# Last stage of a ViT-plus-mixture-of-experts kernel: down projection written row by row, bias added a stage earlier, one add moved to GpSimd

## Chip, cores and metric

The kernel runs on one core of a Trainium2 chip. The metric is device time in microseconds (us) of one execution, the median of three runs. Engines are named as the profile names them: PE is TensorE (matmul) and PEld its weight load, DVE is VectorE, ACT is ScalarE, POOL is GpSimd, SP is the engine whose queue issues most of the DMAs.

## What is computed

The patch tokens of 128 images (64 patches each and one class token, 128 features) go through a windowed attention and then through a block with 16 experts (two per token), a shared expert and a last feed-forward. Only the end of it matters here:

```python
h = layer_norm(x, ln_in_g, ln_in_b)                       # x: normalised tokens
...
mix = jnp.einsum('bse,ebsd->bsd', comb, ey)               # two experts of each token, weighted
shared = (jax.nn.silu(h @ sw1 + sb1) @ sw2 + sb2) * SHARED_SCALE
moe_out = mix + shared
fh = layer_norm(moe_out, ff_ln_g, ff_ln_b)
ff_out = jax.nn.silu(fh @ ff_w1 + ff_b1) @ ff_w2 + ff_b2
return x + moe_out + ff_out                               # and the caller adds its own residual
```

All of it is float32. The residual that the kernel carries (`r_res`) is the caller's residual plus x.

## The kernel before

There are 8320 tokens: 65 tiles of 128, worked off in 16 groups of four tiles (512 tokens) and a 17th group of one tile (the class tokens). The stages follow one another: patches, attention and routing (to about 510 us of the profiled execution); the expert stage with 80 tiles of 256 rows (to about 797 us); the rest of the shared expert (to about 840 us); and the last stage, which this change is about. Every engine has its instruction stream written out by hand, with semaphores between engines; the order in the code is the order in which each engine works, and an engine that waits holds up all that stands behind it in its stream.

In the last stage one turn of the loop (`step3(q)`) does this on each engine:

- PE: `ff_up(q)` (12 matmuls of 512 columns, L1603), `t_out3(q-1)` (four transposes of the finished output back to rows, L1396), `t_z(q+1)` (four transposes of the next group's normalised rows, L1396), `ff_down(q)` (four matmuls of 512 columns in float32, the weights `fw2_t` stationary, L1619; each float32 matmul shows as two records). The output of `ff_down` is feature by token, so that it has to be transposed before it can be added to rows.
- ACT: `ff_silu(q)` (L795), `z_in(q+1)` (two copies of the transposed rows with scale and bias, L800 and L801), `ff_out(q)` (a copy out of PSUM with the bias `fb2`, L810).
- DVE: `norm(q+1)` (statistics to variance, L1298 and L1301, then the residual add `r_res += moe`, L1303), `z_out(q+1)` (four normalising instructions, L985, which wait for GpSimd's `rstd`), `out3(q-1)` (transposed output plus residual, L1319), `mix0(q+2)` (L1270, writes the buffer `moe` anew), `h4_low(q+1)` (L1307, waits for ACT's L801), `mix1(q+2)` (L1270) and `mix_stats(q+2)` (L1291).
- POOL: `norms3`: waits for the variance and raises it to the power -1/2 (L845, 128x4 elements). It does nothing else in this stage.
- SP: loads expert outputs (`load_gat`), stores finished groups (`store_out`, after `out3`).

In the expert stage the loop `step2` takes 80 tiles; on DVE each tile has `rows_out` (L1215, L1218), `split_rows` (L1232 to L1237, waits for ACT's L764) and `split_w1` (L1225, L1227). SP loads one group of the residual into `r_res` per four tiles, behind the loads of those tiles.

Of the kernel before, what the change touches and what calls it, by code (L numbers as in the profile page):

```python
# [28 lines left out]
P = 128  # L29
D = 128  # L30
# [78 lines left out]
def build(nc, consts, x, tok_w, tok_b, cls_tok, pos, w_c, ln_g, ln_b, r_w, r_b, ew1, eb1, ew2, eb2,  # L109
          sw1, sb1, sw2, sb2, f_g, f_b, fw1, fb1, fw2, fb2, out):  # L110
    with ExitStack() as ctx:
# [23 lines left out]
        spare = sb("spare", [P, 1])  # L135
        cols = sb("cols", [P, V_END])
        sbq = sb("sbq", [P, D])
        pos_t = sb("pos_t", [P, D])


# [51 lines left out]
        oF = carve(GTOK)  # L192
# [90 lines left out]
        def tiles_of(b, w=D):  # L283
# [59 lines left out]
        ffd_done, oF_ready, tout3_done, out_ready, out_stored = (  # L343
            sem("ffd_done"), sem("oF_ready"), sem("tout3_done"), sem("out_ready"), sem("out_stored"))
# [4 lines left out]
        DVE_STEPS, DVE_STEPS3 = A_STEPS + R_STEPS, 3  # L349

        def bc(ap, shape):
            return ap.to_broadcast(shape)
# [20 lines left out]
        def col(n):  # L373
            return cols[:, n:n + 1]
# [35 lines left out]
        def _(sp):  # L410
# [109 lines left out]

            sp.wait_ge(r_free, 16 * (GROUPS + 1))
            sp.wait_ge(hT_free, 16 * (GROUPS + 1))
            for dst, src in ((fw1_t, fw1), (fw2_t, fw2.rearrange("(c p) d -> p c d", p=P))):
                sp.dma_start(dst, src).then_inc(w3_loaded, 16)
            load_ht(EARLY)
            load_ht(EARLY + 1)
            with sp.Fori(1, 1 + GROUPS) as i:
                for n in range(4):
                    expert_loads(i * 4 + n, 4 + n)
                sp.dma_start(r_res[:, bass.ds(i * GTOK - GTOK, GTOK)].rearrange("p (t d) -> p t d", t=GT),  # L530
                             r_dram[:, bass.ds(i * GT - GT, GT)]).then_inc(r_loaded, 16)
# [48 lines left out]
        def _(act):  # L580
# [227 lines left out]
            def ff_out(q, nt=GT):  # L808
                act.wait_ge(ffd_done, q + 1)
                act.activation(oF[:, 0:nt * P], bank[4][:, 0:nt * P], ACT.Identity, bias=col(V_FB2)).then_inc(oF_ready, 1)  # L810

            ht_high(EARLY)
            ht_high(EARLY + 1)
            for i in range(EARLY, EARLY + 3):
# [7 lines left out]
            def step3(q, k, h, z1=GT, now=GT):  # L822
                ff_silu(q, q * EC, now)
                if z1:
                    z_in(q + 1, z1)
                ff_out(q, now)

            groups(act, 0, GROUPS - 2, step3)
            one(step3, GROUPS - 2)
# [4 lines left out]
        @block.gpsimd  # L834
        def _(pool):
            pool.memset(neghalf[:, :], -0.5).then_inc(neghalf_set, 1)
            pool.wait_ge(neghalf_set, 1)
            for n in range(8):
                zero_gap(pool, *POOL_GAPS[n], gap_zeroed_pool)
            pool.wait_ge(wp_t, W_TILES)  # L840
            zero_gap(pool, *POOL_GAPS[8], gap_zeroed_pool)
            pool.wait_ge(gap_zeroed_pool, len(POOL_GAPS))
            def rstd(var_ready, n, dst, var, ready):
                pool.wait_ge(var_ready, n)
                pool.tensor_tensor(dst, var, neghalf[:, 0:var.shape[1]], ALU.pow).then_inc(ready, 1)  # L845

            pool.wait_ge(memset_done, 1)
            for u in range(2):
                at = E * CAP + u * EROWS
                pool.dma_start(z_rows[at:at + EROWS].rearrange("(p h) d -> p h d", p=P), zsrc).then_inc(z_free[u], 16)  # L850
            rstd(cls_var, 1, rstd1[:, 0:1], var1[:, 0:1], cls_rstd)

            def scatter(r, k, nt=GT):

                pool.wait_ge(z_ready, r + 1)
                pool.wait_ge(pos_ready, r + 1)
                plain(pool)
                for t in range(nt):
                    for s in range(TOPK):
                        n = t * TOPK + s  # L860
                        pool.indirect_dma_start(z_rows, bass.IndirectOffsetOnAxis(posg[k][:, n:n + 1], 0),  # L861
                                                z[k][:, t], None).then_inc(z_free[k], 16)

            def norms(g):
                rstd(var1_ready, g + 1, rstd1[:, :], var1[:, :], rstd1_ready)
                rstd(var2_ready, g + 1, rstd2[:, :], var2[:, :], rstd2_ready)

            def step(g, k, h):
                norms(g)
                scatter(g - 1, 1 - k)  # L870

            norms(0)
            norms(1)
            scatter(0, 0, 1)
            groups(pool, 2, GROUPS, step)
            rstd(var2_ready, GROUPS + 1, rstd2[:, :], var2[:, :], rstd2_ready)
            scatter(GROUPS - 1, 1)
            scatter(GROUPS, 0)


            def store_y(j, n):
# [19 lines left out]
            with pool.Fori(2, GROUPS + 1) as q:  # L901
                norms3(q)


        @block.vector
        def _(dve):
# [345 lines left out]
            split_w1(1, 1, 0)  # L1252
            for j in range(4):
                step2(j, j)
            dve.wait_ge(w3_loaded, 32)
            tlink(dve.tensor_copy(fw1h, fw1_t))
            dve.tensor_tensor(fw1l, fw1_t, fw1h, ALU.subtract).then_inc(fw_parts, 1)
            with dve.Fori(1, EXPERT_TILES // 4 - 1) as i:
                for n in range(4):
                    step2(i * 4 + n, 4 + n, i - 1)  # L1260
            for j in range(EXPERT_TILES - 4, EXPERT_TILES + 1):
                step2(j, j)

# [30 lines left out]
            def norm(q, nt=GT):  # L1294
# [7 lines left out]
                res = r_res[:, bass.ds(q * GTOK, nt * D)].rearrange("p (t d) -> p t d", t=nt)  # L1302
                dve.tensor_tensor(res, res, moe[:, 0:nt], ALU.add).then_inc(dve_step3, 1)  # L1303

            def h4_low(q, nt=GT):
                dve.wait_ge(h4T_ready, q + 1)
# [2 lines left out]
            def z_out(q, nt=GT):  # L1309
# [4 lines left out]
                step_of(q, 3)  # L1314

            def out3(q, nt=GT):
                dve.wait_ge(tout3_done, q + 1)
                res = r_res[:, bass.ds(q * GTOK, nt * D)].rearrange("p (t d) -> p t d", t=nt)
                dve.tensor_tensor(res, tiles_of(7)[:, 0:nt], res, ALU.add).then_inc(out_ready, 1)  # L1319

            def step3(q, k, h_, out=GT, m1=GT, m2=GT):

# [2 lines left out]
                    norm(q + 1, m1)  # L1325
                    z_out(q + 1, m1)
                if out:
                    out3(q - 1, out)
                if m2:
                    mix0(q + 2, k, h_ + 1, m2)  # L1330
                if m1:
# [38 lines left out]
            out3(GROUPS, 1)  # L1370


        @block.tensor
        def _(pe):
# [247 lines left out]
            def t_out3(q, nt=GT):  # L1622
                pe.wait_ge(oF_ready, q + 1)
                pe.wait_ge(out_ready, q + 1)
                transposes(lambda t: bank[7][:, t * P:(t + 1) * P], lambda t: oF[:, t * P:(t + 1) * P], nt, tout3_done)

            pe.wait_ge(w3_loaded, 32)
# [10 lines left out]
            sh_down(GROUPS)  # L1638
            pe.wait_ge(shr_ready, GROUPS + 1)

            def step3(q, k, h, out=True, z1=GT, now=GT):

                ff_up(q, now)
                if out:
                    t_out3(q - 1)
                if z1:
                    t_z(q + 1, z1)
                ff_down(q, now)

            step3(0, 0, 0, out=False)  # L1650
# [3 lines left out]
            t_out3(GROUPS, 1)  # L1654


# [23 lines left out]
```

## Time and profile before

| | us |
|---|---|
| median of three runs | 981.6 |
| the three runs | 980.67, 981.6, 985.46 |
| the profiled execution: its time | 984.36 |
| the profiled execution: its span, first to last instruction | 982.5 |
| busy in the span: PE, DVE, ACT, POOL | 879.5, 685.4, 578.1, 429.5 |
| mean granted TensorE clock (share of full) | 0.97 |

The span is one execution; its time has 1.86 us around it and lies 2.76 us above the median. Busy shares are averages over stages with different limits, so the argument goes by the rows of two stages, not by these totals.

### The profile page before, as it was taken

To read this page: it belongs to the slowest core of one execution; us is meant where nothing else is said; L and a number is where in the kernel's file an instruction comes from. 1 tells how busy PE (TensorE), PEld (TensorE's weight loads), DVE (VectorE), ACT (ScalarE), POOL (GpSimd) and SP (SyncE) were. 2 spreads that over 40 slices of the span, in tenths; PEclk is the share of its full clock that TensorE was granted. 3 is DMA by queue.
4 is the path that set the end of the run, shared out by engine and by line. 5 is a ranking of instruction groups with operands and counts; after the bars stand their busy time and mean duration, and the time that the engine had idled before them with its cause. 6 is when DMAs were issued, how large, how long until landed. Compare 5 with 4: busy or idle time off the path is not lost.

```text
span 982.5 us, 21483 instructions
## 1 busy us (share of the span) xinstructions
PE 879.5 (90%) x5474; PEld 750.4 (76%) x5474; DVE 685.4 (70%) x2305; ACT 578.1 (59%) x1016; POOL 429.5 (44%) x357
## 2 busy tenths in 40 slices
PE   1798999999999999998709999999999978988885
PEld 1687878888888888886609999999999967655553
DVE  8458778787888878877616676676766745678872
ACT  2555676766766666667505555566656544555553
POOL 7012345555555555553533655666656630111110
PEclk9799999999999999999959999999999998999998
DMA  9999999999888888422278888888888832133321
GB/s 225 226 227 214 226 238 247 243 248 239 228 228 223 225 229 226 128 78 90 75 212 253 243 251 248 247 249 247 253 237 242 230 127 68 36 95 95 95 77 39
DMA packets 193770, 186.89 MB, mean 190 GB/s; under 512 B 16397, under 2 KB 168170, under 8 KB 193482
## 3 DMA queue, kind: packets, MB, share of 16 engines
q1 hardware_dynamic: 182064, 165.64, 63.7%
q0 software_dynamic: 9376, 19.42, 5.9%
q10 hardware_dynamic: 2298, 1.46, 0.6%
q8 instruction: 12, 0.20, 0.1%
q14 instruction: 20, 0.16, 0.1%
HBM read 150.42 MB, written 36.04 MB: 190 GB/s over the span
## 4 chain that ended last, share of the span: by engine, by line
PE 54%; issue 19%; DVE 13%; DMA 5%; POOL 5%; SPq 2%; ACT 1%; DVEq 0%; POOLq 0%; ACTq 0%
PE bank L1391 19%; PE bank L1575 13%; PE bank L1564 11%; POOL rstd L845 3%; PE bank L1396 3%; DMA region<-in_x 2%; PE bank L1553 2%; DVE xh L985 1%; PE bank L1405 1%; PE bank L1413 1%; DMA y_tok<-region,dsti 1%; PE bank L1427 1%; DVE st L976 1%; DVE region L912 1%; POOL region L390 1%
## 5 line engine op out<-in xcount | busy, mean ns | idle before, releaser
L1391 PE MATMUL bank<-xf,wp 128*128 128x256 f32 x1280 | 311.4, 389 | 1.4 <-ACT xf L623 1.4
L1391 PEld LDWEIGHTS bank<-xf,wp 128*128 128x128 f32 x1280 | 233.7, 189 | 42.1 <-ACT xf L623 1.7
L845 POOL TENSOR_TENSOR rstd<-var,neghalf 128x4 f32<-128x4 f32 (+2 forms) x51 | 95.2, 1866 | 361.0 <-DVE var L994 148.8
L886 POOL DMA_INDIRECT y_tok<-region,dsti x160 | 168.0, 1050 | 130.4 <-DVE region L1218 91.6
L774 ACT ACTIVATE region<-bank,cols 128x256 f32<-128x256 f32 x320 | 135.0, 478 | 116.3 <-PE bank L1564 116.3
L623 ACT ACTIVATE xf<-region 128x1024 f32<-128x1024 f32 x160 | 174.4, 1136 | 2.5 <-PE bank L1391 2.5
L861 POOL DMA_INDIRECT z_rows<-z,posg x130 | 149.1, 1147 | 37.6 <-issue 37.6
L1575 PE MATMUL bank<-region 128*128 128x128 f32 x1280 | 155.8, 275 | 0.0
L1575 PEld LDWEIGHTS bank<-region 128*128 128x128 f32 x1280 | 149.9, 192 | 0.0
L1564 PE MATMUL bank<-parts 128*128 128x256 f32 x960 | 135.1, 290 | 2.4 <-DVE parts L1237 1.2
L1564 PEld LDWEIGHTS bank<-parts 128*128 128x128 f32 x960 | 120.4, 191 | 3.8 <-issue 3.2
L912 DVE COPY region<-region 32x1792 f32<-32x1792 f32 x96 | 104.5, 1089 | 22.5 <-DMA region<-in_x 19.9
L1232 DVE CAST parts<-region 128x256 fp32r<-128x256 f32 x80 | 23.5, 294 | 59.2 <-ACT region L764 38.5
L1619 PE MATMUL bank<-region 128*128 128x512 f32 (+1 forms) x136 | 58.6, 574 | 0.0
L1227 DVE TENSOR_TENSOR parts<-region,parts 128x512 fp32r<-128x512 f32 x80 | 55.7, 697 | 2.7
L1603 PE MATMUL bank<-parts,wparts 128*128 128x512 f32 (+1 forms) x204 | 54.6, 416 | 0.5 <-DVE region L1016 0.5
L1553 PE MATMUL bank<-cst,region 128*128 128x128 f32 x160 | 31.4, 279 | 21.2 <-DMA region<-z_rows 21.2
L764 ACT ACTIVATE region<-bank,cols 128x256 f32<-128x256 f32 x80 | 45.2, 565 | 8.8 <-PE bank L1553 8.8
L1603 PEld LDWEIGHTS bank<-parts,wparts 128*128 128x128 f32 x204 | 37.5, 188 | 15.1 <-issue 7.7
L795 ACT ACTIVATE region<-bank,cols 128x512 f32<-128x512 f32 (+1 forms) x68 | 45.1, 670 | 3.5 <-PE bank L1603 3.4
L1396 PE MATMUL bank<-cst,region 128*128 128x128 f32 x130 | 21.0, 284 | 24.9 <-DVE region L985 24.4
L1225 DVE CAST parts<-region 128x512 fp32r<-128x512 f32 x80 | 34.1, 426 | 12.2 <-DMA region<-in_L_ffn_ew 11.8
(181 smaller groups left out, 1236.1 us busy)
## 6 DMA issues: line engine op xcount, KB each, us to landing
region<-in_x SPq DMA_DIRECT2D x384, 196.0 KB
region<-in_L_ffn_ew SPq DMA_DIRECT2D x160, 256.0 KB
region<-z_rows SPq DMA_DIRECT2D x80, 130.0 KB
region<-y_tok SPq DMA_DIRECT2D x16, 512.0 KB, 5.9
out<-region SPq DMA_DIRECT2D x65, 64.0 KB
ht_dram<-hT SPq DMA_DIRECT2D x16, 256.0 KB, 4.7
r_dram<-rr SPq DMA_DIRECT2D x16, 256.0 KB, 4.2
region<-ht_dram SPq DMA_DIRECT2D x16, 256.0 KB, 3.3
```

Source lines behind the costliest of these rows:

```text
L623: ins = act.activation(xquad[i].rearrange("p q t j -> p t q j"), src[:, :, 4 * i:4 * i + 4].rearrange("p t (q j) -> p t q j", j=2), ACT.Copy)
L774: act.activation(ehT[n % 2][:, c], bank[1 + c][:, 0:EROWS], ACT.Silu, bias=bias[c])\
L845: pool.tensor_tensor(dst, var, neghalf[:, 0:var.shape[1]], ALU.pow).then_inc(ready, 1)
L861: pool.indirect_dma_start(z_rows, bass.IndirectOffsetOnAxis(posg[k][:, n:n + 1], 0), z[k][:, t], None).then_inc(z_free[k], 16)
L886: pool.indirect_dma_start(y_tok, bass.IndirectOffsetOnAxis(dsti[n % 2][:, i:i + 1], 0), yout[n % 2][:, i], None).then_inc(y_free[n % 2], 16)
L912: dve.tensor_copy(dst, src).then_inc(block_moved, 1)
L1227: dve.tensor_tensor(w1l[n % 2], w1b[n % 4], w1h[n % 2], ALU.subtract).then_inc(w1l_ready, 1)
L1391: ins = pe.matmul(out_cols, wp[:, s], cols_in, start=s == 0, stop=s == MAIN - 1)
L1564: ins = pe.matmul(bank[1 + c][:, 0:EROWS], w[n % 2][:, c * P:(c + 1) * P], v[n % 2], start=i == 0, stop=i == len(terms) - 1)
L1575: ins = pe.matmul(bank[5 + n % 2][:, i * P:(i + 1) * P], ehT[n % 2][:, c, i * P:(i + 1) * P], w2b[n % 4][:, c], start=c == 0, stop=c == EC ...
L1603: ins = pe.matmul(dst, w[:, c * P:(c + 1) * P], v[:, 0:nt * P], start=i == 0, stop=i == len(terms) - 1)
L1619: ins = pe.matmul(bank[4][:, 0:nt * P], fw2_t[:, c], ffs[:, c, 0:nt * P], start=c == 0, stop=c == EC - 1)
```

## The change

What it does:

- `ff_down(q, k)` is turned round: the activations `ffs` are stationary, 128 tokens at a time, and the weights `fw2_t` stream, so that each of 16 matmuls of 128 columns writes rows of tokens. The output lands in one of two PSUM banks (4 and 7, in turn).
- `ff_out` on ACT and `t_out3` on PE are gone, with the buffer `oF`. `out3` on DVE reads the output of `ff_down` in PSUM and adds the residual.
- The bias `fb2` is added to the residual rows on DVE in the expert stage (`fb2_rows`, one 128x512 add per group, after the first of every four tiles), from a copy spread over all partitions (`fbq`, one more DMA of 64 KB). SP loads the residual group ahead of the four tiles instead of behind them. The loop of the expert stage on DVE is cut to 16 turns, the last two turns are written out.
- The add `r_res += moe` moves from DVE to POOL, right behind the power. `mix0(q+2)`, which writes `moe` anew, waits for it (`res_ready`), and so does `out3`.

```diff
@@ expert stage, SP
-            for dst, src in ((fw1_t, fw1), (fw2_t, fw2.rearrange("(c p) d -> p c d", p=P))):
+            for dst, src in ((fw1_t, fw1), (fw2_t, fw2.rearrange("(c p) d -> p c d", p=P)),
+                             (fbq[:, :], fb2.partition_broadcast(P))):
...
@@ ACT, step3
-                ff_out(q, now)
...
@@ POOL
-            def norms3(q):
+            def norms3(q, nt=GT):
 
                 rstd(var4_ready, q + 1, rstd1[:, :], var1[:, :], rstd4_ready)
+                res = r_res[:, bass.ds(q * GTOK, nt * D)].rearrange("p (t d) -> p t d", t=nt)
+                pool.tensor_tensor(res, res, moe[:, 0:nt], ALU.add).then_inc(res_ready, 1)
...
@@ DVE, expert stage
+            def fb2_rows(g, nt=GT):
+
+                dve.wait_ge(r_loaded, g * 16 + 16)
+                res = r_res[:, bass.ds(g * GTOK, nt * D)].rearrange("p (t d) -> p t d", t=nt)
+                dve.tensor_tensor(res, res, bc(fbq[:, :].unsqueeze(1), [P, nt, D]), ALU.add)
...
@@ DVE, mix0
                     dve.wait_ge(z4_ready, q)
+                    dve.wait_ge(res_ready, q)
...
@@ PE
-            def ff_down(q, nt=GT):
-
+            def ff_down(q, k, nt=GT):
+
+                if not (isinstance(q, int) and q == 0):
+                    pe.wait_ge(out_ready, q)
                 for c in range(EC):
                     pe.wait_ge(u_used, q * EC + c + 1)
-                    ins = pe.matmul(bank[4][:, 0:nt * P], fw2_t[:, c], ffs[:, c, 0:nt * P], start=c == 0, stop=c == EC - 1)
+                    for t in range(nt):
+                        ins = pe.matmul(bank[FFD_BANK[k]][:, t * P:(t + 1) * P], ffs[:, c, t * P:(t + 1) * P], fw2_t[:, c],
+                                        start=c == 0 and t == 0, stop=c == EC - 1 and t == nt - 1)
```

How the streams stand at the two places. On POOL, one turn of the loop of the last stage before:

```order
L901 UNCONDITIONAL_BRANCH
L901 ISA
L845 TENSOR_TENSOR rstd<-var,neghalf 128x4
L901 REGISTER_ALU
L901 COMPARE_AND_BRANCH
```

and POOL after (L842 is the same power, L896 the new add on `r_res` and `moe`, which both lie in the tensor `region`):

```order
L900 UNCONDITIONAL_BRANCH
L900 ISA
L842 TENSOR_TENSOR rstd<-var,neghalf 128x4
L896 ISA
L896 TENSOR_TENSOR region<-region 128x512
L900 REGISTER_ALU
L900 COMPARE_AND_BRANCH
```

The add stands directly behind the power, with a register instruction (ISA) and no wait between them.

On DVE, from the statistics of the next group to the output add, one turn before (L1303 is the residual add, L985 `z_out`, L1319 `out3`):

```order
L1298 BN_AGGR mv<-st 128x2 x4
L1282 REGISTER_ALU
L1301 TENSOR_SCALAR var1<-mv 128x4
L1303 ISA
L1303 TENSOR_TENSOR region<-region 128x512
L985 TENSOR_SCALAR region<-region,mv,rstd1 128x128 x4
L1282 REGISTER_ALU
L1319 ISA
L1319 TENSOR_TENSOR region<-bank7,region 128x512
```

and after (L1314 is the variance, L1330 `out3`):

```order
L1311 BN_AGGR mv<-st 128x2 x4
L1295 REGISTER_ALU
L1314 TENSOR_SCALAR var1<-mv 128x4
L985 TENSOR_SCALAR region<-region,mv,rstd1 128x128 x4
L1330 ISA
L1330 TENSOR_TENSOR region<-bank7,region 128x512
```

The residual add has left the place between the variance and `z_out`; the rest keeps its order.

## Rows read from the trace of the kernel before

**Rows 1.** Stretches: us, busy PE PEld DVE ACT POOL, PEclk, DMA share, GB/s.

```profile
640.00:740.00 100.00, 98.76 (x862) 98.53 (x862) 68.43 (x202) 58.44 (x152) 60.80 (x58) 1.00 0.84 245
840.60:970.06 129.46, 115.24 (x442) 72.47 (x442) 97.85 (x356) 76.65 (x111) 22.45 (x16) 1.00 0.27 78
```

**Rows 2.** Instructions in order of time, one turn: start us, us, engine, line, operation.

```profile
865.91 0.17 DVE L1301 TENSOR_SCALAR var<-mv 128x4 f32<-128x4 f32 x1
866.05 0.69 DVE L1303 TENSOR_TENSOR region<-region 128x512 f32 x1
866.16 1.45 POOL L845 TENSOR_TENSOR rstd<-var,neghalf 128x4 f32<-128x4 f32 x1 [6.84 <-DVE var L1301]
...
867.65 1.12 DVE L985 TENSOR_SCALAR region<-region,mv,rstd 128x128 f32<-128x128 f32 x4 [0.90 <-POOL rstd L845]
868.67 0.69 DVE L1319 TENSOR_TENSOR region<-bank,region 128x512 f32 x1
...
868.82 0.66 PE L1396 MATMUL bank<-cst,region 128*128 128x128 f32 x4 [1.01 <-DVE region L985]
...
869.27 1.14 DVE L1270 SCALAR_TENSOR_TENSOR region<-region,w_all 128x128 f32<-128x128 f32 x4
...
870.19 0.77 ACT L801 ACTIVATE parts<-bank,cols 128x512 fp32r<-128x512 f32 x1
...
870.99 0.69 DVE L1307 TENSOR_TENSOR parts<-region,parts 128x512 fp32r<-128x512 f32 x1 [0.58 <-ACT parts L801]
...
874.20 0.17 DVE L1301 TENSOR_SCALAR var<-mv 128x4 f32<-128x4 f32 x1
```

**Rows 3.** Same view elsewhere: the power on POOL beside other DVE instructions.

```profile
424.78 1.09 DVE L912 COPY region<-region 32x1792 f32<-32x1792 f32 x1
424.84 1.93 POOL L845 TENSOR_TENSOR rstd<-var,neghalf 128x4 f32<-128x4 f32 x1 [6.14 <-DVE var L994]
...
963.70 0.28 DVE L1303 TENSOR_TENSOR region<-region 128x128 f32<-128x128 f32 x1
...
963.86 1.01 POOL L845 TENSOR_TENSOR rstd<-var,neghalf 128x4 f32<-128x4 f32 x1 [5.26 <-DVE var L1301]
```

**Rows 4.** Same view, start of the kernel: memsets on POOL, copies on DVE.

```profile
0.88 12.62 POOL L390 MEMSET region<- 32x1792 f32 x8
...
10.32 1.34 DVE L925 COPY zeros<-cst 128x4 f32<-128x4 f32 x1
```

**Rows 5.** DVE groups by form: busy us, mean ns of one, idle before.

```profile
L985 DVE TENSOR_SCALAR region<-region,mv,rstd 128x128 f32<-128x128 f32 x65 | 18.2, 344 | 15.4 <-POOL rstd L845 15.4
...
L969 DVE TENSOR_SCALAR vcls<-rr,cst 128x128 f32<-128x128 f32 x1 | 0.3, 286 | 0.0
...
L1303 DVE TENSOR_TENSOR region<-region 128x128 f32<-128x128 f32 x1 | 0.3, 282 | 0.0
...
L1001 DVE TENSOR_SCALAR sbq<-sbq 128x128 f32<-128x128 f32 x1 | 0.2, 221 | 0.0
```

**Rows 6.** Chain of waits, POOL and its sequencer (POOLq) in one turn.

```profile
849.61 0.07 POOL rstd L845
...
849.79 0.04 POOLq L901
```

**Rows 7.** PE in order of time, shared expert: 16 records of 128 columns.

```profile
799.73 1.95 PE L1464 MATMUL bank<-region,xf 128*128 128x128 f32 x16
801.43 1.63 PE L1453 MATMUL bank<-parts,wparts 128*128 128x512 f32 x6
```

**Rows 8.** Chain of waits, end of the kernel.

```profile
973.30 0.38 ACT region L810
...
974.09 0.29 DVE region L1319
```

**Rows 9.** Waits of 540 to 780: who for whom, total us, times, longest.

```profile
DVE parts L1232 <- ACT region L764: 30.7, 51, 0.9
...
PE bank L1564 <- DVE parts L1237: 1.2, 1, 1.2
```

More of the change, by code:

```diff
@@ L137, in build @@
         sbq = sb("sbq", [P, D])
+        fbq = sb("fbq", [P, D])
         pos_t = sb("pos_t", [P, D])
@@ L191, in build @@
         h4T = carve(GTOK)
-        oF = carve(GTOK)
         ffs = carve(EC * GTOK).rearrange("p (c r) -> p c r", c=EC)
@@ L342, in build @@
             sem("var4_ready"), sem("rstd4_ready"), sem("z4_ready"), sem("tz_done"), sem("h4T_ready"))
-        ffd_done, oF_ready, tout3_done, out_ready, out_stored = (
-            sem("ffd_done"), sem("oF_ready"), sem("tout3_done"), sem("out_ready"), sem("out_stored"))
+        ffd_done, res_ready, out_ready, out_stored = (
+            sem("ffd_done"), sem("res_ready"), sem("out_ready"), sem("out_stored"))
         wait_carried = sem("wait_carried")
@@ L348, in build @@
         FF_BANK = (0, 1, 2, 3)
-        DVE_STEPS, DVE_STEPS3 = A_STEPS + R_STEPS, 3
+        FFD_BANK = (4, 7)
+        DVE_STEPS, DVE_STEPS3 = A_STEPS + R_STEPS, 2
         def bc(ap, shape):
@@ L527, in _ @@
             with sp.Fori(1, 1 + GROUPS) as i:
+                sp.dma_start(r_res[:, bass.ds(i * GTOK - GTOK, GTOK)].rearrange("p (t d) -> p t d", t=GT),
+                             r_dram[:, bass.ds(i * GT - GT, GT)]).then_inc(r_loaded, 16)
                 for n in range(4):
                     expert_loads(i * 4 + n, 4 + n)
-                sp.dma_start(r_res[:, bass.ds(i * GTOK - GTOK, GTOK)].rearrange("p (t d) -> p t d", t=GT),
-                             r_dram[:, bass.ds(i * GT - GT, GT)]).then_inc(r_loaded, 16)
             sp.dma_start(r_res[:, PATCH_TILES * D:], r_dram[:, PATCH_TILES]).then_inc(r_loaded, 16)
@@ L806, in ff_silu @@
                     silu3(n + c, FF_BANK[c], ffs[:, c], col(V_FB1 + c), nt * P)
-            def ff_out(q, nt=GT):
-                act.wait_ge(ffd_done, q + 1)
-                act.activation(oF[:, 0:nt * P], bank[4][:, 0:nt * P], ACT.Identity, bias=col(V_FB2)).then_inc(oF_ready, 1)
             ht_high(EARLY)
@@ L893, in _ @@
                     store_y(i * 2 + n, n)
-            def norms3(q):
+            def norms3(q, nt=GT):
                 rstd(var4_ready, q + 1, rstd1[:, :], var1[:, :], rstd4_ready)
+                res = r_res[:, bass.ds(q * GTOK, nt * D)].rearrange("p (t d) -> p t d", t=nt)
+                pool.tensor_tensor(res, res, moe[:, 0:nt], ALU.add).then_inc(res_ready, 1)
             for q in range(2):
                 norms3(q)
-            with pool.Fori(2, GROUPS + 1) as q:
+            with pool.Fori(2, GROUPS) as q:
                 norms3(q)
+            norms3(GROUPS, 1)
         @block.vector
@@ L1254, in _ @@
                 step2(j, j)
-            dve.wait_ge(w3_loaded, 32)
+            dve.wait_ge(w3_loaded, 48)
             tlink(dve.tensor_copy(fw1h, fw1_t))
             dve.tensor_tensor(fw1l, fw1_t, fw1h, ALU.subtract).then_inc(fw_parts, 1)
-            with dve.Fori(1, EXPERT_TILES // 4 - 1) as i:
+            def fb2_rows(g, nt=GT):
+                dve.wait_ge(r_loaded, g * 16 + 16)
+                res = r_res[:, bass.ds(g * GTOK, nt * D)].rearrange("p (t d) -> p t d", t=nt)
+                dve.tensor_tensor(res, res, bc(fbq[:, :].unsqueeze(1), [P, nt, D]), ALU.add)
+            with dve.Fori(1, 1 + GROUPS) as i:
                 for n in range(4):
                     step2(i * 4 + n, 4 + n, i - 1)
+                    if n == 0:
+                        fb2_rows(i - 1)
+            for i in range(1 + GROUPS, EXPERT_TILES // 4 - 1):
+                for n in range(4):
+                    step2(i * 4 + n, i * 4 + n)
+            fb2_rows(GROUPS, 1)
             for j in range(EXPERT_TILES - 4, EXPERT_TILES + 1):
@@ L1301, in norm @@
                 dve.tensor_scalar(var1[:, 0:nt], mv[:, 0:nt, 1], EPS, None, ALU.add).then_inc(var4_ready, 1)
-                res = r_res[:, bass.ds(q * GTOK, nt * D)].rearrange("p (t d) -> p t d", t=nt)
-                dve.tensor_tensor(res, res, moe[:, 0:nt], ALU.add).then_inc(dve_step3, 1)
             def h4_low(q, nt=GT):
@@ L1313, in z_out, with out3 @@
                 normalise(z4, moe, mv, rstd1, nt).then_inc(z4_ready, 1)
-                step_of(q, 3)
-            def out3(q, nt=GT):
-                dve.wait_ge(tout3_done, q + 1)
+            def out3(q, k, nt=GT):
+                dve.wait_ge(res_ready, q + 1)
+                dve.wait_ge(ffd_done, q + 1)
                 res = r_res[:, bass.ds(q * GTOK, nt * D)].rearrange("p (t d) -> p t d", t=nt)
-                dve.tensor_tensor(res, tiles_of(7)[:, 0:nt], res, ALU.add).then_inc(out_ready, 1)
+                dve.tensor_tensor(res, tiles_of(FFD_BANK[k])[:, 0:nt], res, ALU.add).then_inc(out_ready, 1)
             def step3(q, k, h_, out=GT, m1=GT, m2=GT):
@@ L1327, in step3 @@
                 if out:
-                    out3(q - 1, out)
+                    out3(q - 1, 1 - k, out)
                 if m2:
@@ L1369, in _ @@
             step3(GROUPS, 0, GROUPS // 2, m1=0, m2=0)
-            out3(GROUPS, 1)
+            out3(GROUPS, 0, 1)
         @block.tensor
@@ L1613, in ff_up @@
                     in_parts(bank[FF_BANK[c]][:, 0:nt * P], c, ((fw1h, h4h), (fw1h, h4l), (fw1l, h4h)), nt)
-            def ff_down(q, nt=GT):
+            def ff_down(q, k, nt=GT):
+                if not (isinstance(q, int) and q == 0):
+                    pe.wait_ge(out_ready, q)
                 for c in range(EC):
                     pe.wait_ge(u_used, q * EC + c + 1)
-                    ins = pe.matmul(bank[4][:, 0:nt * P], fw2_t[:, c], ffs[:, c, 0:nt * P], start=c == 0, stop=c == EC - 1)
+                    for t in range(nt):
+                        ins = pe.matmul(bank[FFD_BANK[k]][:, t * P:(t + 1) * P], ffs[:, c, t * P:(t + 1) * P], fw2_t[:, c],
+                                        start=c == 0 and t == 0, stop=c == EC - 1 and t == nt - 1)
                 ins.then_inc(ffd_done, 1)
[L1622 to L1627, printed above, removed]
+            pe.wait_ge(w3_loaded, 48)
             pe.wait_ge(fw_parts, 1)
@@ L1639, in _, with step3 @@
             pe.wait_ge(shr_ready, GROUPS + 1)
-            def step3(q, k, h, out=True, z1=GT, now=GT):
+            def step3(q, k, h, z1=GT, now=GT):
                 ff_up(q, now)
-                if out:
-                    t_out3(q - 1)
                 if z1:
                     t_z(q + 1, z1)
-                ff_down(q, now)
-            step3(0, 0, 0, out=False)
+                ff_down(q, k, now)
+            step3(0, 0, 0)
             groups(pe, 1, GROUPS - 1, step3)
```

1 line of the change is left out of this document (removed).

## The prediction, made before the changed kernel was run

> **What bounds the kernel now.** I first read the busy shares by stretch [rows 1]. In the expert stage TensorE is busy for 98.76 of 100 us, so only what makes TensorE wait costs anything there. In the last stage it is busy for 115.24 of 129.46 us, at full clock: it waits in every turn. So I read one turn in order of time [rows 2]. It repeats every 874.20 - 865.91 = 8.29 us. TensorE stands still for 1.01 us of it, in front of the transposes of the next group, and waits for VectorE's L985. L985 has waited 0.90 us for GpSimd's power. The reader is to follow a ring: VectorE writes the variance (865.91), GpSimd raises it (866.16 to 867.61), VectorE normalises (867.65 to 868.77), TensorE transposes (868.82), ScalarE copies twice (the second until 870.96), VectorE's L1307 starts at 870.99, then the second half of the mixing, the statistics and the next variance. Every link starts within about 0.15 us of the end of the one before. The last stage is bound by the latency of this ring, not by an engine.
>
> What lies off the ring costs nothing as long as its cover holds: the residual add L1303 (866.05 to 866.74) runs while GpSimd works; L1319 and the first half of the mixing (868.67 to 870.41) run while TensorE and ScalarE work, and 0.58 us of waiting follow them. ScalarE's copy L810 and TensorE's transposes of the output are off the ring too.
>
> **The change part by part.**
>
> *Transposes and copy gone.* They give nothing per turn: TensorE's wait of 1.01 us grows instead. The exception is the end of the kernel, where nothing covers them: the copy starts at 973.30 and the last output add at 974.09 [rows 8]; that add now starts where the copy did. -0.8 us, once.
>
> *Down projection turned round.* 32 records of 128 columns instead of 8 of 512. A chain of the same form with activations stationary takes (801.43 - 799.73)/16 = 0.106 us a record, weight loads hidden [rows 7], so 32 take 3.4 us; they stream as many columns as the eight did. TensorE's turn of 8.29 - 1.01 = 7.28 us [rows 2] loses the output's transposes (0.66, as the other four) and is not the bound: 0 us. The two banks in turn take the wait for `out_ready` off it: the add it waits for is a turn old.
>
> *The power without the residual add beside it.* L1303 looks hidden, but it isn't free. The power takes 1.93 us when a VectorE copy of 1.09 us starts just before it, 1.45 beside the 0.69 us residual add, 1.01 beside one of 0.28 us [rows 2, 3]. In all three it ends 0.87 to 0.90 us after the VectorE instruction ends (426.77 - 425.87, 867.61 - 866.74, 964.87 - 963.98). So GpSimd is held until VectorE's instruction is done. With the add gone the power should take 1.0 us, as in the shortest row: -0.44 us of the ring per turn; -0.58 if it shrank to 0.87.
>
> *The add on GpSimd.* It stands behind the power without a wait, and GpSimd's sequencer goes on 0.18 us after it has started the power (849.79 against 849.61 [rows 6]), so the add is ready when the power ends and starts at once, as the eight memsets did that ran without a gap (12.62 us [rows 4]). VectorE's L985 comes 0.04 us after the power's end. The question is whether the add then holds L985. Two rows say so. L985 is of VectorE's fast kind: with a single tensor 128x128 takes 0.221 us, with two tensors 0.282, and each per-partition scalar adds 0.06 (0.286 with one, L985's 0.344 with two) [rows 5]. The copies are single-tensor instructions too, and such a copy, of four elements, took 1.34 us at the start of the kernel while GpSimd's memsets ran [rows 4]; an instruction of that size takes 0.17 [rows 2]. A GpSimd instruction thus holds such a VectorE instruction nearly for its own length, as VectorE held the power.
>
> How long is the add? No row shows one. A memset of 1792 elements takes 12.62/8 = 1.58 us, 0.88 ns an element [rows 4]. The add moves 512 elements three times, two in and one out. If the three overlap it takes 0.45 us, one after the other 1.35, with 0.1 more to start 1.45; two reads in turn and the write beside them make 0.9 + 0.1 = 1.0 us. I take 1.0, since two operands of one instruction are the nearest to two memset passes. So the ring gains +1.0 and loses 0.44: +0.56 us a turn. It counts for 16 groups: the first one stands alone before the loop, in a stretch where TensorE only waits for it, and 15 in turns; the class tokens' group has a small add and slack. 16 x 0.56 = +9.0 us.
>
> The Trainium skill (GPSIMD Engine Reference, "Elementwise — side-by-side cycle accounting") gives 4497 ns for such an add of 2048 elements; my estimate from it is 1.12 us for 512, by which this term would be 16 x 0.68 = +10.9 us. No run here shows it yet.
>
> The same skill (SBUF — State Buffer, "SBUF: two separate sides") says that the port pair of VectorE and GpSimd is locked by whichever instruction starts first, for its whole length, and that an add with two SBUF inputs on VectorE counts only against a GpSimd instruction that reads SBUF. That agrees with the power's waits beside the residual add [rows 2, 3], and it speaks against this change, which takes away the lesser collision and makes a longer one.
>
> *The bias adds in the expert stage.* 16 x 0.69 = 11 us of VectorE. Cover: ahead of L1232 VectorE waits for ScalarE 51 times, 30.7 us in total, 0.60 us each [rows 9], and the add stands right before L1232. 0.09 us is left over per add, and TensorE has waited for VectorE only once (1.2 us) in 240 us. In tiles where VectorE runs late and has no such wait the add shows in part. I take +0.5 us; bounds 0 and 16 x 0.15 = 2.4. If the cover were gone altogether it would be 11 us. The extra DMA and the earlier residual loads go through SP ahead of the tiles' loads; a residual load has always come once in four tiles, so only the first shift counts: 0, at most 0.5.
>
> *Sum.* +9.0 - 0.8 + 0.5 = +8.7 us. On the profiled execution: 982.5 + 8.7 = 991.2 of span, 993.1 with the 1.86 us around it. That execution lay 2.76 us above the median; the median becomes 981.6 + 8.7 = 990.3 us.
>
> **The rivals.**
>
> *L985 goes first, or isn't held: faster.* If the four instructions of L985 get in before the add, the add runs from 868.77 on and ends 1.0 us later; the first half of the mixing, which now waits for it, starts at 869.8 instead of 869.27, and its 0.58 us of slack just take that. The ring keeps the 0.44: 16 x -0.44 - 0.8 + 0.5 = -7.3 us, 974.3. With an add of 1.45 us the mixing would give back 0.4 of it, 981. For: VectorE's four stand in a row and could keep the add out. Against: [rows 4, 6], GpSimd is ready first. Chance 0.22.
>
> *A short add: no change.* From a hold of 0.44 us on the change costs; at 0.45 to 0.7 us it comes to 0 to +4 us, 981 to 986. For: the lower bound. Against: two operands. Chance 0.15.
>
> *TensorE becomes the bound: slower still.* If each record took twice its 0.106 us, since weight loads showed or the longer wait let the clock fall by half, TensorE would need 7.28 - 0.66 + 3.4 = 10.0 us a turn: 16 x 1.7 - 0.3 = +27 us, 1009. It decides from 5.1/32 = 0.16 us a record on. Against: [rows 7], and the full clock over waits of 1 us [rows 1, 2]; for: the wait grows. Chance 0.05.
>
> **How the numbers follow.** The forecast (the add holds L985) has 0.58: 990.3 us, with its own range from a hold of 0.7 us (16 x 0.26 - 0.3 = +3.9, 985.5) to 1.45 (16 x 1.01 - 0.8 + 2.4 = +17.8, 999.4). The rivals have 0.22, 0.15 and 0.05. For 8 in 10 the range must reach into the faster rival: 974 to 997 leaves out its lower end and the forecast's upper end. Half a per cent, 4.9 us, is about what a measurement of this kernel can tell from no change. Slower than 986.5: 0.55 of the forecast and the 0.05, 0.60. Within: the rest of the forecast, the short add and the faster rival's upper end, 0.03 + 0.13 + 0.05 = 0.21. Faster than 976.7: 0.19.
>
> **What would show it.** In the changed profile the power takes 1.0 us instead of 1.45 (right: the old add held it). One of L985's four instructions shows 1.2 us or more, or starts late, and TensorE's wait ahead of the transposes grows from 1.01 to above 2 us (right: the new add holds it); if all four stay at 0.344 and the mixing starts later instead, the faster rival is right. The turn is 8.85 us, or 7.85. The 16 records of the new down projection still stand 0.106 us apart. The expert stage keeps its length within a microsecond. I am wrong in the main if the turn gets shorter.

## The result, and the profile after

The changed kernel takes 992.01 us (median of ten runs, 990.01 to 994.06), the kernel before 984.43 us in the runs beside it (ten, 980.67 to 987.35, the three shown above among them). The ratio is 1.0079, 95% interval 1.006 to 1.0099: slower by 7.6 us. The profiled execution of the changed kernel took 994.85 us with a span of 993.0.

Busy time by stretch, the expert stage and 14 turns of the last stage of the changed kernel (us, busy PE PEld DVE ACT POOL, PEclk, DMA share, GB/s); it answers to [rows 1]:

```profile
640.00:740.00 100.00, 98.82 (x861) 98.34 (x860) 72.58 (x207) 58.35 (x150) 61.37 (x58) 1.00 0.84 245
845.17:968.37 123.20, 98.73 (x677) 86.68 (x676) 95.77 (x321) 59.17 (x85) 31.59 (x28) 1.00 0.28 79
```

The expert stage is as it was: TensorE fills 98.82 of 100 us, VectorE carries 4 us more per 100 (the bias adds). In the last stage TensorE is busy for 98.73 of 123.20 us, at full granted clock, less than before: the stage still waits for its ring.

The changed kernel in order of time (start us, us, engine, line, operation): the first variance of the loop, one turn that answers to [rows 2], and the end. L842 is the power, L896 the new add, L1330 the output add, L1633 the down projection, L1614 the up projection.

```profile
845.17 0.17 DVE L1314 TENSOR_SCALAR var<-mv 128x4 f32<-128x4 f32 x1
...
880.38 0.17 DVE L1314 TENSOR_SCALAR var<-mv 128x4 f32<-128x4 f32 x1
880.63 1.02 POOL L842 TENSOR_TENSOR rstd<-var,neghalf 128x4 f32<-128x4 f32 x1 [6.54 <-DVE var L1314]
881.62 1.26 POOL L896 TENSOR_TENSOR region<-region 128x512 f32 x1
881.69 2.05 DVE L985 TENSOR_SCALAR region<-region,mv,rstd 128x128 f32<-128x128 f32 x4 [1.13 <-POOL rstd L842]
...
883.80 0.66 PE L1407 MATMUL bank<-cst,region 128*128 128x128 f32 x4 [1.80 <-DVE region L985]
...
884.29 3.74 PE L1633 MATMUL bank<-region 128*128 128x128 f32 x32
...
885.97 0.69 DVE L1318 TENSOR_TENSOR parts<-region,parts 128x512 fp32r<-128x512 f32 x1 [0.58 <-ACT parts L803]
...
889.18 0.17 DVE L1314 TENSOR_SCALAR var<-mv 128x4 f32<-128x4 f32 x1
...
968.37 0.17 DVE L1314 TENSOR_SCALAR var<-mv 128x4 f32<-128x4 f32 x1
...
975.77 3.00 PE L1614 MATMUL bank<-parts,wparts 128*128 128x512 f32 x12
978.61 0.27 PE L1407 MATMUL bank<-cst,region 128*128 128x128 f32 x1
978.71 3.73 PE L1633 MATMUL bank<-region 128*128 128x128 f32 x32
982.20 1.54 PE L1614 MATMUL bank<-parts,wparts 128*128 128x128 f32 x12
...
984.79 0.29 DVE L1330 TENSOR_TENSOR region<-bank,region 128x128 f32<-128x128 f32 x1 [1.55 <-PE bank L1633]
```

The reader is to see the power at 1.02 us instead of 1.45, the add starting the moment the power ends (881.62), and the four instructions of L985 taking 2.05 us instead of 1.12. TensorE's wait ahead of the transposes has grown from 1.01 to 1.80 us. One turn is 889.18 - 880.38 = 8.80 us; over 14 turns, (968.37 - 845.17)/14 = 8.80. The same view of the kernel before, the same two variances and its end:

```profile
841.14 0.17 DVE L1301 TENSOR_SCALAR var<-mv 128x4 f32<-128x4 f32 x1
...
956.97 0.17 DVE L1301 TENSOR_SCALAR var<-mv 128x4 f32<-128x4 f32 x1
...
963.33 3.31 PE L1603 MATMUL bank<-parts,wparts 128*128 128x512 f32 x12
966.48 0.71 PE L1396 MATMUL bank<-cst,region 128*128 128x128 f32 x5
967.02 3.60 PE L1619 MATMUL bank<-region 128*128 128x512 f32 x8
970.06 1.85 PE L1603 MATMUL bank<-parts,wparts 128*128 128x128 f32 x12
971.75 0.62 PE L1396 MATMUL bank<-cst,region 128*128 128x128 f32 x4
972.21 1.06 PE L1619 MATMUL bank<-region 128*128 128x128 f32 x8
```

Its 14 turns take (956.97 - 841.14)/14 = 8.27 us each. So a turn has lost 0.53 us.

Which of L985's four instructions was held, and how long the add is, stands in the view by line of the changed kernel (count: shortest/median/longest in ns, first and last start):

```profile
L985 DVE TENSOR_SCALAR region<-region,mv,rstd x65: 333/336/1317, 816.8 to 976.9; 128x128 f32<-128x128 f32 x65
L896 POOL TENSOR_TENSOR region<-region x17: 452/1264/1295, 816.8 to 976.8; 128x512 f32 x14, 128x512 f32<-128x512 f32 x2, 128x128 f32<-128x128 f32 x1
```

The first of the four takes up to 1.317 us (1.286 in the turn above); in that turn the others take 0.334 to 0.336.

The end of the changed kernel in the chain of waits, which answers to [rows 8]:

```profile
982.45 1.29 PE bank L1614 x12
983.74 0.96 PE bank L1633 x8
...
984.79 0.29 DVE region L1330
```

No copy and no transpose is left between the last matmul and the last add. From the start of the up projection of the last full group to the last output add it was 974.09 - 963.33 = 10.76 us, and is 984.79 - 975.77 = 9.02.

Where the span went, from these two executions: it is 993.0 - 982.5 = 10.5 us longer. 2.9 of that lie ahead of the expert stage, where no code changed (its first matmul started at 510.96 and now at 513.89; it moves by some us from kernel to kernel). The other 7.6 are: 8.4 for the 15 turns from the up projection of group 0 to that of group 15, 0.8 on the way from the expert stage to the first of them (the hold of the first group lies there), and 0.3 in the expert stage; taken back are 1.74 at the end and 0.2 in the last store. 7.6 is also the difference of the two medians.

### The profile page after: what moved, and what is told of

It reads as the page before. It is cut to its first block and busy times, and to the rows that moved or that the text cites. A ratio compares the mean times of both kernels' runs of the same rounds, so it can differ in the third digit from the quotient of the medians.

```text
span 993.0 us, 22078 instructions
## 1 busy us (share of the span) xinstructions
PE 878.7 (88%) x5793; PEld 778.4 (78%) x5793; DVE 699.9 (70%) x2305; ACT 567.2 (57%) x999; POOL 444.6 (45%) x374
## 5 line engine op out<-in xcount | busy, mean ns | idle before, releaser
L842 POOL TENSOR_TENSOR rstd<-var,neghalf 128x4 f32<-128x4 f32 (+2 forms) x51 | 88.6, 1738 | 359.5 <-DVE var L994 151.3
L1586 PE MATMUL bank<-region 128*128 128x128 f32 x1280 | 155.8, 275 | 0.0
L1586 PEld LDWEIGHTS bank<-region 128*128 128x128 f32 x1280 | 149.9, 192 | 0.0
L1633 PE MATMUL bank<-region 128*128 128x128 f32 x520 | 60.9, 275 | 0.0
L1633 PEld LDWEIGHTS bank<-region 128*128 128x128 f32 x520 | 59.4, 192 | 0.1
L1614 PE MATMUL bank<-parts,wparts 128*128 128x512 f32 (+1 forms) x204 | 49.6, 392 | 0.5 <-DVE region L1016 0.5
L1564 PE MATMUL bank<-cst,region 128*128 128x128 f32 x160 | 31.4, 279 | 20.6 <-DMA region<-z_rows 20.6
L985 DVE TENSOR_SCALAR region<-region,mv,rstd 128x128 f32<-128x128 f32 x65 | 33.5, 573 | 19.2 <-POOL rstd L842 19.2
L1407 PE MATMUL bank<-cst,region 128*128 128x128 f32 x65 | 11.2, 295 | 37.1 <-DVE region L985 37.1
```

The costliest lines, as they stand in the source:

```text
L1586: ins = pe.matmul(bank[5 + n % 2][:, i * P:(i + 1) * P], ehT[n % 2][:, c, i * P:(i + 1) * P], w2b[n % 4][:, c], start=c == 0, stop=c == EC ...
L1614: ins = pe.matmul(dst, w[:, c * P:(c + 1) * P], v[:, 0:nt * P], start=i == 0, stop=i == len(terms) - 1)
L1633: ins = pe.matmul(bank[FFD_BANK[k]][:, t * P:(t + 1) * P], ffs[:, c, t * P:(t + 1) * P], fw2_t[:, c], start=c == 0 and t == 0, stop=c == E ...
```

## The experiments

H is the theory of the prediction: the add, queued right behind the power, holds VectorE's normalising instructions for nearly its own length, and the power was held by the old add. The rival W says that the price is the mixing's wait for GpSimd, or a fixed cost of a second GpSimd instruction, wherever it stands. The first four kernels ran beside the kernel before, which took 981.99 us there (median of 23 runs).

**The add put back on VectorE.** All else of the change stays.

```diff
@@ POOL, norms3
-                res = r_res[:, bass.ds(q * GTOK, nt * D)].rearrange("p (t d) -> p t d", t=nt)
-                pool.tensor_tensor(res, res, moe[:, 0:nt], ALU.add).then_inc(res_ready, 1)
@@ DVE, norm, behind the variance
+                res = r_res[:, bass.ds(q * GTOK, nt * D)].rearrange("p (t d) -> p t d", t=nt)
+                dve.tensor_tensor(res, res, moe[:, 0:nt], ALU.add).then_inc(res_ready, 1)
```

> The changed kernel with one part undone: the residual add is back on VectorE, between the variance and L985; everything else of the change stays. Theory H (GpSimd's add, queued behind the power, holds VectorE's L985): the power is long again (1.45 us), L985 is not held (1.12 us), the turn falls from 8.80 to 8.29 us; 16 x -0.51 = -8 us against the changed kernel. Against the kernel before that leaves the end of the kernel (-0.8) and the bias rows (+0.3): -0.5 us, no change. Rival P (the turn is longer because of the turned-round down projection, its waits or the bias rows): the turn stays at 8.8 us and the time at +0.8% against before.

It took 980.24 us, ratio 0.9971 (0.9952 to 0.9989). In order of time:

```profile
871.97 0.69 DVE L1314 TENSOR_TENSOR region<-region 128x512 f32 x1
872.10 1.43 POOL L842 TENSOR_TENSOR rstd<-var,neghalf 128x4 f32<-128x4 f32 x1 [6.83 <-DVE var L1312]
873.56 1.12 DVE L983 TENSOR_SCALAR region<-region,mv,rstd 128x128 f32<-128x128 f32 x4 [0.90 <-POOL rstd L842]
```

The power is back at 1.43 us, the four normalising instructions at 1.12, the turn at 8.27. So the transposes, the copy, the turned matmuls and the bias adds together cost no time in a turn; the whole loss is the move of the add. The kernel is 1.75 us faster than before, more than expected. Its trace puts that at the end of the kernel: from the up projection of the last full group to the last output add it takes 9.03 us, where the kernel before takes 10.76.

**The add alone moved.** The kernel before, with only GpSimd's add.

```diff
@@ POOL, norms3 of the kernel before
                 rstd(var4_ready, q + 1, rstd1[:, :], var1[:, :], rstd4_ready)
+                res = r_res[:, bass.ds(q * GTOK, nt * D)].rearrange("p (t d) -> p t d", t=nt)
+                pool.tensor_tensor(res, res, moe[:, 0:nt], ALU.add).then_inc(res_ready, 1)
@@ DVE, norm
-                res = r_res[:, bass.ds(q * GTOK, nt * D)].rearrange("p (t d) -> p t d", t=nt)
-                dve.tensor_tensor(res, res, moe[:, 0:nt], ALU.add).then_inc(dve_step3, 1)
```

> The kernel before with one part done alone: the residual add on GpSimd behind the power, with the wait of the mixing for it; down projection, copy, transposes and bias as before. Theory H: power 1.01 us, L985's four 2.06 us, turn 8.80 us; 16 x 0.51 = +8.2 us against before, nothing given back at the end of the kernel: ratio 1.008. Rival P: turn 8.29 us, ratio 1.000.

991.72 us, ratio 1.009 (1.006 to 1.012). In order of time:

```profile
881.79 1.01 POOL L846 TENSOR_TENSOR rstd<-var,neghalf 128x4 f32<-128x4 f32 x1 [6.54 <-DVE var L1306]
...
882.78 1.26 POOL L900 TENSOR_TENSOR region<-region 128x512 f32 x1
882.84 2.06 DVE L989 TENSOR_SCALAR region<-region,mv,rstd 128x128 f32<-128x128 f32 x4 [1.12 <-POOL rstd L846]
```

The same three numbers and the same turn (8.80 us) as in the full change: this one edit carries the whole of it.

**The add behind the normalising instructions.** One wait on GpSimd lets VectorE go first.

```diff
@@ POOL, norms3
                 rstd(var4_ready, q + 1, rstd1[:, :], var1[:, :], rstd4_ready)
+                pool.wait_ge(z4_ready, q + 1)
```

> The changed kernel, GpSimd waits for L985 to be done before its add. Theory H: power 1.01 us, L985's four 1.12 us; the add of 1.26 us starts where L985 ends and the first half of the mixing waits for it: it ends 0.3 us after ScalarE's copy instead of 0.58 before it, so the turn is 8.29 - 0.44 + 0.3 = 8.15 to 8.2 us, 16 x -0.1 - 0.5 = -2 us against before, ratio 0.997 to 0.999. Rival W (what costs is that the mixing waits for the add, not that L985 is held): the wait is longer here, so the turn should be above 8.80 us and the time above the changed kernel's.

982.49 us, ratio 1.0004 (0.9984 to 1.0025). The turn is 8.51 us, not the 8.15 to 8.2 expected. In order of time:

```profile
869.97 1.01 POOL L842 TENSOR_TENSOR rstd<-var,neghalf 128x4 f32<-128x4 f32 x1 [4.87 <-DVE var L1315]
871.02 1.11 DVE L986 TENSOR_SCALAR region<-region,mv,rstd 128x128 f32<-128x128 f32 x4 [1.13 <-POOL rstd L842]
...
872.34 1.27 POOL L897 TENSOR_TENSOR region<-region 128x512 f32 x1 [1.35 <-DVE region L986]
...
873.97 1.14 DVE L1283 SCALAR_TENSOR_TENSOR region<-region,w_all 128x128 f32<-128x128 f32 x4 [1.23 <-POOL region L897]
875.03 0.69 DVE L1319 TENSOR_TENSOR parts<-region,parts 128x512 fp32r<-128x512 f32 x1
```

H's part holds: with VectorE first, L986 takes 1.11 us, and the turn is shorter than 8.80 although the mixing now waits 1.23 us for GpSimd. W would have had it no shorter than 8.80. What was missed is the time of two handoffs: the add starts 0.21 us after L986 ends (872.34 against 872.13), and the mixing 0.36 us after the add ends (873.97 against 873.61). ScalarE's second copy ended at 874.33, but L1319 starts only at 875.03, 0.70 us late, and the ring pays nearly all of that (8.51 against the 7.85 of the next kernel, whose mixing doesn't come late).

**The output add in the power's shadow, the residual add behind the normalising instructions, both on VectorE.** If a VectorE instruction that reads PSUM doesn't hold the power, this has neither collision.

```diff
@@ POOL: the add is gone, as above
@@ DVE, step3
                     norm(q + 1, m1)
-                    z_out(q + 1, m1)
                 if out:
                     out3(q - 1, 1 - k, out)
+                if m1:
+                    z_out(q + 1, m1)
+                    res_add(q + 1, m1)
```

> The changed kernel with the residual add on VectorE again, but behind L985, and the output add (PSUM and SBUF operands) moved ahead of L985, under the power. Theory H: the output add has one SBUF operand and does not hold the power (in the kernel before, a power of 8 columns took 1.64 us beside such an add and 1.67 beside nothing), so the power takes 1.01 us, L985's four 1.12 us, and VectorE has as much off the ring as before; the turn is 8.29 - 0.44 = 7.85 us, 16 x -0.44 - 0.5 = -7.5 us against before, ratio 0.992 to 0.993: faster than both kernels. Rival S (any VectorE add under the power holds it): power 1.45 us, turn 8.29 us, ratio 0.999 to 1.000.

972.59 us, ratio 0.9897 (0.9864 to 0.993): 9.4 us faster than the kernel before, and so faster than both. In order of time:

```profile
877.93 1.01 POOL L842 TENSOR_TENSOR rstd<-var,neghalf 128x4 f32<-128x4 f32 x1 [6.85 <-DVE var L1312]
877.98 0.69 DVE L1332 TENSOR_TENSOR region<-bank,region 128x512 f32 x1
878.97 1.12 DVE L983 TENSOR_SCALAR region<-region,mv,rstd 128x128 f32<-128x128 f32 x4 [0.29 <-POOL rstd L842]
...
880.00 0.69 DVE L1316 TENSOR_TENSOR region<-region 128x512 f32 x1
```

The power takes 1.01 us with a 0.69 us add beside it, the normalising instructions 1.12. Which of the two starts first doesn't matter here: in the turn shown it is the power, in the one before the add (870.05 against 870.08), and the power takes 1.01 us in all turns. The turn is 7.85 us, as expected: 0.42 less than before, nearly the power's 0.43. Sixteen groups at 0.42 are 6.7 us, and the end of the kernel gives 1.74 more, as with the add put back; together 8.5 of the 9.4. The 0.992 to 0.993 expected lie at the upper end of the interval.

**Half the add.** If the hold is the add's length, it shrinks with it. This kernel leaves out the residual add for two tiles of each group of four.

```diff
@@ POOL, norms3
-                res = r_res[:, bass.ds(q * GTOK, nt * D)].rearrange("p (t d) -> p t d", t=nt)
-                pool.tensor_tensor(res, res, moe[:, 0:nt], ALU.add).then_inc(res_ready, 1)
+                na = min(nt, 2)
+                res = r_res[:, bass.ds(q * GTOK, na * D)].rearrange("p (t d) -> p t d", t=na)
+                pool.tensor_tensor(res, res, moe[:, 0:na], ALU.add).then_inc(res_ready, 1)
```

> The changed kernel with GpSimd's residual add cut to two of a group's four tiles (256 columns); the other half of the residual adds is left out. Theory H (the add holds VectorE's normalising instructions nearly for its own length): the add takes about 0.7 us (half of 1.26, and some start), the four normalising instructions take about 1.12 + 0.4 = 1.5 us instead of 2.05, and the turn falls from 8.80 to about 8.25 us. Rival W (the price is a fixed one: the wait of the mixing for GpSimd, or a handoff that any second GpSimd instruction costs): the four instructions stay near 2 us or the turn stays above 8.6 us. The length of the add also tells its slope: (1.26 - add)/256 per column.

One run, 978.87 us, beside 981.27 of the kernel before. In order of time:

```profile
870.35 0.17 DVE L1315 TENSOR_SCALAR var<-mv 128x4 f32<-128x4 f32 x1
870.60 1.02 POOL L842 TENSOR_TENSOR rstd<-var,neghalf 128x4 f32<-128x4 f32 x1 [6.54 <-DVE var L1315]
871.59 0.73 POOL L897 TENSOR_TENSOR region<-region 128x256 f32 x1
871.65 1.52 DVE L986 TENSOR_SCALAR region<-region,mv,rstd 128x128 f32<-128x128 f32 x4 [1.13 <-POOL rstd L842]
...
878.61 0.17 DVE L1315 TENSOR_SCALAR var<-mv 128x4 f32<-128x4 f32 x1
```

The add takes 0.73 us, the normalising instructions 1.52, the turn 8.26: H's three numbers. A price that doesn't depend on the length of the add is ruled out. From 256 to 512 columns the add grows from 0.724 to 1.264 us (medians of the two kernels), 2.1 ns a column, which leaves 0.18 us that don't depend on the length.

**A second GpSimd add ahead of the first.** Its output goes to a buffer that nobody reads.

```diff
@@ POOL, norms3
                 rstd(var4_ready, q + 1, rstd1[:, :], var1[:, :], rstd4_ready)
+                pool.tensor_tensor(scr[:, 0:nt], moe[:, 0:nt], moe[:, 0:nt], ALU.add)
                 res = r_res[:, bass.ds(q * GTOK, nt * D)].rearrange("p (t d) -> p t d", t=nt)
                 pool.tensor_tensor(res, res, moe[:, 0:nt], ALU.add).then_inc(res_ready, 1)
```

> The changed kernel with a second GpSimd add of the same size (mixed rows plus mixed rows, into a buffer that nobody reads) between the power and the residual add. Theory H says that a queued GpSimd instruction of this kind holds the normalising instructions; it leaves open how many in a row get ahead of them. If VectorE gets in as soon as the first add ends (H1): the first of the four instructions again takes about 1.3 us, the second add then waits for VectorE or runs beside the output add, the mixing starts late, and the turn is 8.8 to 9.8 us. If GpSimd keeps the way until its queue is empty (H2): the first instruction takes about 2.6 us and the turn is about 8.80 + 1.26 = 10.1 us. Rival W (only a fixed price per group): the normalising instructions stay at 2.05 us and the turn at 8.8.

One run, 1004.67 us. In order of time:

```profile
871.39 1.01 POOL L843 TENSOR_TENSOR rstd<-var,neghalf 128x4 f32<-128x4 f32 x1 [6.30 <-DVE var L1316]
872.38 1.03 POOL L896 TENSOR_TENSOR region<-region 128x512 f32<-128x512 f32 x1
872.44 2.80 DVE L987 TENSOR_SCALAR region<-region,mv,rstd 128x128 f32<-128x128 f32 x4 [1.12 <-POOL rstd L843]
873.38 1.25 POOL L898 TENSOR_TENSOR region<-region 128x512 f32 x1
...
875.29 0.76 PE L1409 MATMUL bank<-cst,region 128*128 128x128 f32 x4 [2.57 <-DVE region L987]
...
875.85 5.30 PE L1635 MATMUL bank<-region 128*128 128x128 f32 x32
```

and L987 alone at the boundary of the two adds (873.4 to 873.6; shortest/median/longest in ns of the two instructions that run there):

```profile
L987 DVE TENSOR_SCALAR region<-region,mv,rstd x2: 1064/1181/1298, 872.4 to 873.4; 128x128 f32<-128x128 f32 x2
```

Two of the four instructions are held, one by each add: 1.064 and 1.298 us, the other two at 0.336. So VectorE gets in when the first add ends, but for one instruction only; the next GpSimd instruction then goes ahead again. That is H1, with an alternation it didn't name. It isn't H2 (one instruction of 2.6 us), nor W (no further hold). The hold is 2.80 - 1.12 = 1.68 us and ten of the 14 turns are 9.52 to 9.55. The one shown is 9.64 and three others are longer, so that the mean is 9.64; the reason is told at the end.

The turn against the hold (what the four normalising instructions take above 1.12 us), in all kernels whose power runs unheld and whose mixing doesn't come late (for two adds, the turn of those ten):

| kernel | add on GpSimd, us | four normalising, us | hold, us | turn, us | 7.85 + hold |
|---|---|---|---|---|---|
| output add in the power's shadow | none | 1.12 | 0 | 7.85 | 7.85 |
| half the add | 0.73 | 1.52 | 0.40 | 8.26 | 8.25 |
| the change | 1.26 | 2.05 | 0.93 | 8.80 | 8.78 |
| the add alone moved | 1.26 | 2.06 | 0.94 | 8.80 | 8.79 |
| two adds | 1.03 and 1.25 | 2.80 | 1.68 | 9.53 | 9.53 |

The turn pays the hold in full, to within 0.02 us.

**The bias adds** needed no run of their own. The expert stage, from the first to the last weight load of its up projection, took 274.6 us before and 274.8 after; without bias adds it took 274.0 in the kernel with the add alone moved, and with them 274.0, 275.1, 273.2, 274.1 and 273.6 in the five others. No cost can be told from this spread. The waits of the changed kernel from 540 to 785 us (who for whom, total us, times, longest), which answer to [rows 9]:

```profile
DVE parts L1232 <- ACT region L766: 27.3, 47, 1.0
...
PE bank L1575 <- DVE parts L1237: 1.2, 1, 1.2
```

VectorE's waits for ScalarE have shrunk from 30.7 to 27.3 us, and TensorE still has waited for VectorE once.

## Why the prediction was right, and where it was not

- **The ring.** Right. The bound is the latency ring; the turn follows the hold of one VectorE instruction one for one, over five kernels.
- **The power.** Predicted 1.45 to 1.0, -0.44 us; measured 1.02, -0.43. That the old add held it is shown: with the add back it takes 1.43.
- **The add and its hold.** The step that decides the sign: the add starts when the power ends and holds L985. Right: it starts at 881.62, L985 is recorded as starting at 881.69, and its first instruction takes 1.286 us instead of 0.336. The add's length was estimated at 1.0 us and is 1.26; the hold was put at the whole length and is 0.93. The two misses nearly cancel, by luck: the first instruction waits until the add ends (882.88) and ends 0.1 us behind it, since its own 0.336 us lie mostly inside the wait. The turn was to be 8.85 us, and is 8.80. Of the two signs named for the hold, one instruction of 1.2 us or more came; TensorE's wait above 2 us didn't, it is 1.80 (see the down projection).
- The Trainium skill (GPSIMD Engine Reference, "Elementwise — side-by-side cycle accounting") gives 4497 ns for 2048 elements, from which 1.12 us was estimated for 512. The trace has 1.26; the slope agrees within a few per cent (2.1 ns a column here; my estimate from the page's figure is 4497/2048 = 2.2), but the short add carries 0.18 us that scaling down loses. The trace decides.
- The exclusive lock that the Trainium skill describes (SBUF — State Buffer, "SBUF: two separate sides") agrees with these runs: an add on VectorE with two SBUF inputs lengthens the power to 1.43 us, an add with one input in PSUM leaves it at 1.01, and the GpSimd add holds a VectorE instruction to its own end.
- **The end of the kernel.** This term was mis-sized: predicted -0.8 us, for the last copy and transposes only; measured -1.74. The step "the exception is the end of the kernel" looked at the last of three sets of output transposes. Behind the last full group TensorE runs without a wait, so the two other sets of transposes in the rows of before above (L1396 at 966.48 and 971.75) lay on the path too. From the start of each row to that of the next, the first set shrinks from 0.54 to 0.10 us and the second from 0.46 to nothing. The last stretch, from the last down projection to the last add, falls from 974.09 - 972.21 = 1.88 us to 984.79 - 983.58 = 1.21, which is the part that was predicted; the matmuls between give the other 0.17.
- **Down projection.** Predicted at 0.106 us a record; measured in the same way, from start to start, (982.20 - 978.71)/32 = 0.109. That is 3.49 us, where the eight records before took 3.04 (967.02 to 970.06), and the prediction gave TensorE's turn nothing for this. It still costs nothing in a turn, since TensorE waits; the 0.45 us come out of that wait, which is 1.80 us and not above 2.
- **Bias adds.** Predicted +0.5 us with 0 as the lower bound; the runs show nothing that stands out of 2 us of spread.
- **The sum.** Predicted +8.7 us, measured +7.6. The forecast of 990.3 us was made on the median of three runs, 981.6; ten runs gave 984.43. So the base was 2.8 us too low and the change put 1.1 us too high; that the two partly cancel is luck. The 16 groups cost 8.4 + 0.8 = 9.2 us in the two spans, for 9.0 predicted; what the sum missed is mainly the end of the kernel.
- **The rivals.** The faster rival (L985 first) had the price wrong, apart from not coming about: it let the mixing start with the add's end and found its slack sufficient, 974.3 us. The kernel that forces this order takes 982.49, no different from before: two handoffs of 0.21 and 0.36 us were left out of the sum. The short add would have been right in its arithmetic: half an add gives a turn of 8.26 us, as long as before. TensorE as the bound did not come about in the change.

## What to carry to other kernels

Before an elementwise instruction is moved to GpSimd to free VectorE, look at what VectorE does next. If that is released by GpSimd's previous instruction, the moved one can go first and hold it, here by 0.40 us for 256 columns and 0.93 for 512. What runs on VectorE beside a GpSimd instruction on the ring matters too: here the power kept its 1.01 us beside an add that reads PSUM, and took 1.43 beside one with both inputs in SBUF. The add moved alone cost 9.7 us (981.99 to 991.72); with the rest of the change in place, the same work in another order on VectorE was worth 7.7 (980.24 to 972.59). And where other work has to wait for the moved step, the handoffs at both ends belong in the sum, not only its length.

## What was not expected of the hardware

- **The two engines alternate.** With two GpSimd adds queued, one VectorE instruction got through between them and the next was held again (1.064 and 1.298 us).
- **Two GpSimd adds of one size differ in length:** in the same turn, the one that reads one buffer as both inputs and writes another takes 1.03 us, the one that adds a second buffer to its own output 1.25. Which of these differences it is was not tested.
- **The way from an add to the mixing that waits for it takes 0.36 us,** whichever engine adds: in the kernel with the output add in the shadow the residual add, on VectorE itself, ends at 880.69, and the mixing starts at 881.05. From the power to the normalising instructions it is 0.04 us (870.98 to 871.02 with the add behind). The mixing has a register instruction for its addresses behind the wait, the normalising instructions have none; that this is the difference was not tested.
- **With two adds the granted clock fell in some turns.** The changed kernel keeps 1.00 in its 14 turns with waits of TensorE of 1.80 us. With two adds, TensorE stood still for 2.57 us at 872.7 to 875.3, and the stretch behind it shows a granted clock between the two levels of 1.2 and 2.4 GHz (us, busy PE PEld DVE ACT POOL, PEclk, DMA share, GB/s):

```profile
875.00:880.00 5.00, 4.71 (x28) 4.71 (x29) 4.27 (x15) 1.45 (x2) 0.00 (x0) 0.66 0.10 31
```

  The 32 records of the down projection took 5.30 us there, not 3.74. They took longer in five of the 14 turns (4.65 to 5.37 us), each time behind a wait of 2.53 to 2.57 us. In three of the five the transposes ahead of them, which lie on the ring, took 1.11 or 1.12 us instead of 0.66, and these are the turns of 9.98 and 9.99 us. In three other turns TensorE waited 2.53 to 2.55 us and the down projection took 3.74: the wait alone doesn't decide it, and what does was not tested. So the clock of the third rival does fall in that kernel, and in the changed kernel it did not.
